# Distance products moved behind the next pair's last state sum, two corrections moved to GpSimd

**Profiler page.** One profiled execution on the slowest core, in us unless ns is written; L12 is line 12 of the kernel. 1 busy time (PEld: TensorE's weight loads), 2 busy tenths in 40 slices (PEclk: granted clock), 3 DMA queues, 4 the chain that ended last, 5 costly groups with the idle time before them and its releaser, 6 DMA issues. The chain is left out here.

```text
span 1349.0 us, 20322 instructions
## 1 busy us (share of the span) xinstructions
PE 978.7 (73%) x6561; PEld 895.4 (66%) x6561; DVE 910.0 (67%) x2069; ACT 561.1 (42%) x1247; POOL 659.3 (49%) x599
## 2 busy tenths in 40 slices
PE   3657877787878778477400587299999999999940
PEld 2556766676767667466400476199999999999940
DVE  2899999999999997588798687223333333333318
ACT  3667786868677764344200365012222222222200
POOL 5887868778787871100100077444343444544420
PEclk9799999999999999555555798599999999999985
DMA  7534465554646551123204011297888888899729
GB/s 220 181 123 153 149 175 159 149 180 137 180 147 185 164 169 43 28 40 55 65 0 125 16 56 56 56 328 263 269 269 282 290 295 289 299 305 305 265 72 352
DMA packets 163528, 232.58 MB, mean 172 GB/s; under 512 B 34380, under 2 KB 87996, under 8 KB 162656
## 3 DMA queue, kind: packets, MB, share of 16 engines
q1 hardware_dynamic: 145808, 207.79, 49.4%
q0 software_dynamic: 11280, 19.06, 4.3%
q10 hardware_dynamic: 6336, 4.44, 1.0%
HBM read 203.08 MB, written 23.95 MB: 168 GB/s over the span
## 5 line engine op out<-in xcount | busy, mean ns | idle before, releaser
L940 PE MATMUL st_y_ps<-ident,st_hc 128*128 128x128 f32 x2048 | 273.7, 291 | 113.2 <-DVE st_hc L525 113.2
L940 PEld LDWEIGHTS st_y_ps<-ident,st_hc 128*128 128x128 f32 x2048 | 255.6, 203 | 135.8 <-DVE st_hc L525 135.0
L408 POOL TENSOR_TENSOR st_u<-st_dx,codes 128x1024 f32<-128x1024 f32 x128 | 298.8, 2357 | 43.1 <-DVE st_h L517 42.5
L517 DVE TENSOR_TENSOR_SCAN st_h<-st_da,st_u 128x512 f32<-128x512 f32 x256 | 298.0, 1206 | 9.6 <-POOL st_u L408 9.6
L2079 PE MATMUL mo_h<-mo_xt,w 128*128 128x128 f32 (+17 forms) x2048 | 280.0, 288 | 1.9 <-DVE mo_xt L2176 1.9
L2079 PEld LDWEIGHTS mo_h<-mo_xt,w 128*128 128x128 f32 x2048 | 269.5, 192 | 6.3 <-issue 2.5
L2182 DVE TENSOR_TENSOR mo_inter<-mo_silu,mo_h 128x128 f32<-128x128 f32 (+17 forms) x256 | 77.9, 304 | 248.0 <-ACT mo_silu L2153 247.2
L682 ACT ACTIVATE st_da<-st_delta,st_a_neg 128x510 f32<-128x510 f32 x256 | 171.6, 685 | 67.0 <-DVE st_h L517 60.2
L2020 POOL DMA_INDIRECT outs<-mo_o,choice x95 | 93.4, 983 | 206.4 <-DVE mo_o L2193 192.9
L2153 ACT ACTIVATE mo_silu<-mo_h 128x128 f32<-128x128 f32 (+17 forms) x256 | 74.3, 290 | 284.5 <-PE mo_h L2079 284.5
L525 DVE TENSOR_TENSOR st_hc<-st_h,st_cps 128x1024 f32<-128x1024 f32 x128 | 152.9, 1196 | 0.0
(11 more groups left out here) (329 smaller groups left out, 1359.1 us busy)
## 6 DMA issues: line engine op xcount, KB each, us to landing
codes<-bc SPq DMA_DIRECT2D x256, 256.0 KB, 3.7
w<-in_L_ffn_w_dram SPq DMA_DIRECT2D x128, 512.0 KB, 5.0
wo<-in_L_ffn_wo_dram SPq DMA_DIRECT2D x64, 512.0 KB, 6.9
co_got<-outs SPq DMA_DIRECT2D x16, 512.0 KB, 6.0
wave<-dist SPq DMA_DIRECT2D x16, 274.0 KB
x<-in_x_dram SPq DMA_DIRECT2D x8, 512.0 KB, 8.9
st_cx<-in_ctx_dram SPq DMA_DIRECT2D x8, 512.0 KB, 4.1
dist<-st_dd SPq DMA_DIRECT2D x32, 128.0 KB, 3.0
```

The costliest lines, as they stand in the source:

```text
L408: nc.gpsimd.tensor_tensor(u_sb[k % URING][:, :, :], dx[p % 2][:, :, :], over_chunks(b_sb[k % BRING]), ALU.mult).then_inc(u_ok, 1)
L517: nc.vector.tensor_tensor_scan(h_sb[k % HRING][:, dh, :], da_ps[dh][:, :], u_sb[k % URING][:, dh, :], 0.0, ALU.mult, ALU.add).then_inc(h_o ...
L940: m = nc.tensor.matmul(y_ps[t // 2][:, t % 2, dh * P:(dh + 1) * P], hc_sb[k % RING][:, dh, t * P:(t + 1) * P], K.ident[:, :], start=False, ...
```

**Old kernel.**

- median of 3 runs: 1352.27 us
- the profiled execution's own time: 1350.92 us
- its span: 1349.0 us
- VectorE busy: 910.0 us, 67%
- TensorE matmul busy: 978.7 us, 73%
- GpSimd busy: 659.3 us, 49%
- ScalarE busy: 561.1 us, 42%
- VectorE scans (L517), 256 of them: 298.0 us, 1206 ns each, idle before them 9.6 us
- GpSimd's product with B (L408), 128 of them: 298.8 us, 2357 ns each

**Task.**

```python
delta = softplus((xn @ W_delta) @ W_dt + b_dt)      # xn = layernorm(x)
dA  = exp(delta[..., None] * A)                     # 16 states
dBx = delta[..., None] * Bm[:, :, None, :] * xn[..., None]
h = dA_t * h + dBx_t                                # a scan over the 256 tokens
y = einsum('bdn,bn->bd', h, C_t)
x = x + ys + D * xn
...
aa = sum(a * a)[:, None]; bb = sum(b * b)[None, :]  # a = ctx, b = layernorm(x)
Dist = sqrt(maximum(aa + bb - 2.0 * a @ b.T, 0.0))
```

**Patch.** The two operations `whole` and `lost` move from VectorE's slot 10 to GpSimd's slot 12; `lost` becomes a plain subtraction. TensorE's `products` stood ahead of the state sums of slots 14 and 15 and stand behind those of slot 15 and of slot 0 of the next pair. ScalarE's `take_d` moves from slots 15 and 0 to slots 0 and 1.

```diff
--- before.py
+++ after.py
@@ -380,6 +380,16 @@
             nc.gpsimd.affine_select(out=K.ident[:, :], in_=K.ident[:, :], compare_op=ALU.not_equal, fill=1.0, base=0,
                                     pattern=[[-1, P]], channel_multiplier=1).then_inc(raw, 1)
 
+            def whole(p):
+
+                pool.wait_ge(ez_ok, p + 1)
+                nc.gpsimd.tensor_scalar(az, ez, 1.0, -1.0, ALU.add, ALU.add).then_inc(whole_ok, 1)
+
+            def lost(p):
+
+                pool.wait_ge(whole_ok, p + 1)
+                nc.gpsimd.tensor_tensor(az, ez, az, ALU.subtract).then_inc(lost_ok, 1)
+
             def soft(p):
                 pool.wait_ge(lz_ok, p + 1)
                 pool.wait_ge(lost_ok, p + 1)
@@ -471,6 +481,9 @@
                 if n == 11 and real(p + 2):
                     newton(p + 2)
                     shift(p + 2)
+                if n == 12 and real(p + 1):
+                    whole(p + 1)
+                    lost(p + 1)
                 if n == 14 and real(p + 1):
                     soft(p + 1)
                 if n == 15 and real(p + 1):
@@ -496,17 +509,6 @@
                 for t in range(PTT):
                     m = nc.vector.bn_aggr(mv[p % 2][:, t, :], stats[:, t, :])
                 m.then_inc(mean_ok, 1)
-
-            def whole(p):
-
-                dve.wait_ge(ez_ok, p + 1)
-                nc.vector.tensor_scalar(az, ez, 1.0, -1.0, ALU.add, ALU.add).then_inc(whole_ok, 1)
-
-            def lost(p):
-
-                dve.wait_ge(whole_ok, p + 1)
-                nc.vector.scalar_tensor_tensor(out=az, in0=az, scalar=-1.0, in1=ez, op0=ALU.mult,
-                                               op1=ALU.add).then_inc(lost_ok, 1)
 
             def scans(k):
                 dve.wait_ge(u_ok, k + 1)
@@ -560,9 +562,6 @@
                     mean_d(p - 1)
                 if n == 6 and real(p + 2):
                     mean(p + 2)
-                if n == 10 and real(p + 1):
-                    whole(p + 1)
-                    lost(p + 1)
 
             p, u = LASTP, LASTP % 2
             add_y(p, 0)
@@ -764,9 +763,10 @@
                     decay(k + 1)
                     take_c(k + 1)
                 a, d = real(p + 1), real(p - 1)
-                if n == 0:
-                    if real(p - 2):
-                        take_d(p - 2, 1)
+                if n == 0 and real(p - 2):
+                    take_d(p - 2, 0)
+                if n == 1 and real(p - 2):
+                    take_d(p - 2, 1)
                 if n == 1 and a:
                     normalize(p + 1, 0)
                 if n == 2 and a:
@@ -817,9 +817,8 @@
                         squares(p, (0, 1))
                 if n == 14 and p == LASTP:
                     squares(p, (2, 3))
-                if n == 15 and d:
-                    take_d(p - 1, 0)
             p = LASTP
+            take_d(p - 1, 0)
             rough_scale_d(p)
             normalize_d(p, (0, 1))
             take_d(p - 1, 1)
@@ -964,12 +963,12 @@
                 if n >= 14 and p == LASTP:
                     total(p * N + n)
                     continue
-                if n == 14 and d:
-                    products(p - 1, 0)
-                if n == 15 and d:
-                    products(p - 1, 1)
                 if real(p):
                     total(p * N + n)
+                if n == 15 and d:
+                    products(p - 1, 0)
+                if n == 0 and real(p - 2):
+                    products(p - 2, 1)
 
             p = LASTP
             products(p - 1, 0)
```

**Outcome.** The kernel now needs 6.3% more time.

| | before | after |
|---|---|---|
| median | 1351.56 us (8 runs) | 1437.3 us (8 runs) |
| ratio after to before, 95% interval | | 1.0633 (1.062 to 1.0646) |
| span of the profiled run | 1349.0 us | 1434.7 us |
| VectorE's last row of additions to x in the state stage starts at | 524.62 us | 606.55 us |
| mean granted clock of TensorE, whole span | 0.866 | 0.836 |

The account below looks back on a forecast made before the run. VectorE works without a gap in the state stage, GpSimd nearly as late at pair turns. 1352 + 31 (GpSimd's chain) + 2 (before the first pair) + 19 (fourth scans) = 1404, less 2 for slack: 1402 us, range 1376 to 1414.

Parts of the forecast that it names:

- GpSimd's chain from the exponential's end to the next pair's first scan: At each turn of a pair, GpSimd's work was to take 21.2 us for 16.9, losing about 4.4 us, seven times.
- a pair's fourth scan behind its first: In six pairs, ScalarE's copies ahead of the decays were to bring the fourth scan to 18.0 us, before 14.8: 19 us.
- before the first pair: Ahead of the first pair of the state stage, 2 us more were to be lost.
- 2 taken off for slack: A little slack in the first pair was to take 2 us off the summed time of 1404 us.
- The terms of GpSimd's chain: Correction about 1.2 us, subtraction 2.35, two inputs 4.65, work formerly between 202.52 and 213.11 10.6, next pair's first input 2.35.
- One-input correction about 1.2 us: GpSimd's first correction after the softplus exponential, estimated at half of its 2.35 us addition.
- A pair's third scan starts 9.9 us after its first, and its fourth 18.0: With products and copies moved, the third scan stays near its former 9.7 us; the fourth comes 3.2 us later.
- The 1.68 us wait ahead of the addition to x goes: Distance products held the state sum back, costing 1.68 us ahead of the addition to x; moving them removes this.
- The 1.9 us of VectorE's work taken away: At each pair's turn, the 1.9 us taken off VectorE lie inside the 16.9 us between exponential and next scan.

**Why the prediction was wrong.**

The direction and the chain were right; the size was not: 1402 us was predicted, with 1414 as the upper end, and 1437.3 was measured. A turn is the passage from one pair of batches to the next, and a slot one of a pair's 16 states. The loss in microseconds, measured in the profiled runs:

| term | predicted | measured |
|---|---|---|
| GpSimd's chain from the exponential's end to the next pair's first scan, seven turns | 7 x 4.4 = 31 | 46.9 (6.8 a turn, 5.8 in the first) |
| a pair's fourth scan behind its first, six turns | 6 x 3.2 = 19 | 30.4 (3.8 to 5.9 a turn) |
| before the first pair | 2 | 2.9 |
| behind the state stage | 0 | 3.8 |
| whole kernel | 50, after 2 taken off for slack | 85.7 |

The other 1.7 us are spread over the turns. No run shows where the 3.8 us behind the state stage come from. The terms of GpSimd's chain give 4.3 us a turn and not 4.4, which changes little.

- **The main cause of the measured outcome** is the longer chain of GpSimd's work behind the exponential of the softplus, about 47 of the 85.7 us. GpSimd runs ahead of VectorE, and at slot 12 it has to stop for an exponential that ScalarE makes in its slot 10, with two state inputs behind it. Everything that it owes before the next pair, 23.7 us of work without a gap, then lies between the exponential and that pair's first scan, where 16.9 us passed before: 6.8 us in nearly each of seven turns. Moving only the two corrections made the kernel 58.7 us slower (1410.85 against 1352.19 us), 46.8 of them in this chain. That the order carries much of it, and not only the operations, is shown by putting the same two operations two slots later, behind those two inputs: the chain fell from 23.7 to 19.3 us and the kernel took 1402.44 instead of 1437.3 us, part of that perhaps through TensorE's shorter idle time (5.39 us for 6.22).
- **"One-input correction about 1.2 us": this term was mis-sized.** It was GpSimd's first correction, the two chained additions on one tensor of 128x1024. It took 3.66 us, three times the estimate, which I had made as half of an addition of two tensors; seven times the 2.46 us missing are 17 us. It took as long in the first of its eight times, while VectorE was idle. Without its second chained addition (which leaves out the rounding of 1 + e) it took 2.78 us and the kernel 1427.1 us. The other terms of GpSimd's chain held: 21.2 us predicted plus 2.46 is 23.7, as measured. The Trainium skill, GPSIMD Engine Reference, section 3.1 Elementwise — side-by-side cycle accounting, gives about 2.6 cycles per element for `tensor_tensor`; at the 1.2 GHz of its Specifications that is an estimate of 2.2 us for 1024 elements, and the trace, with 2.35, agrees. The same section has bodies of up to two operations bound by the ports at 1.03 cycles, an estimate of 0.9 us for 1024 elements; the measurement of this operation, 3.66 us, is four times that, and it decides.
- **A pair's third scan starts 9.9 us after its first, and its fourth 18.0: nearly right at full clock, wrong in this kernel.** This is with the products and ScalarE's copies of them in their new places. With the products moved alone the third and fourth scan came 10.1 and 17.6 us after the first, and the kernel took 1368.09 us, where the terms of the prediction for this part alone add up to 1371. In the changed kernel they came 13.0 and 20.55 us after it. The step that failed was to take the durations of matmuls from rows at full clock and add the two losses as if they were independent. GpSimd's delay left TensorE without work for 6.22 us; the granted clock fell to 0.50; the next state sum took 3.78 instead of 1.95 us and the first matmuls of the products 1.91 and 0.97 instead of 1.03 and 0.59, 3.1 us in this turn. Because the change had also put ScalarE's copies, and behind them the decays, in wait for exactly these matmuls, nearly all of the 3.1 us went to VectorE. With TensorE kept busy in that wait by 22 matmuls of no use, the clock stayed at 1.00, the fourth scan came 1.4 to 3.0 us earlier in each of the six turns, 14.2 in all, and the time fell from 1437.3 to 1420.1 us. The Trainium skill, TensorE: Matmul & The Clock Gate, section What's actually happening, says that the half-rate clock is the default and activity releases it; by that rule, the trace agrees.
- **The 1.68 us wait ahead of the addition to x goes: right, and worth nothing.** After the change it is 0.5 us in five of the six turns and nothing in the sixth. But the vector engine waits instead for the decay of the next scan, 2.07 us with the products moved alone.
- **The 1.9 us of VectorE's work taken away** were accounted rightly: they lie within a stretch that GpSimd now sets. VectorE's idle time before the scans rose by 107.9 us; 16.3 of that had stood ahead of the first correction before.

The two moves made apart cost 58.7 us (the corrections) and 15.9 us (the products), together 74.6 of 85.7. That the missing 11 are the slower matmuls in both parts' path fits the 17 us that the filling matmuls gave back, but is not shown: with the corrections moved alone the products already ran at the lower clock and their copies held decays back by 8.7 us, part of the 58.7.

**What to carry to other kernels.**

An engine with idle time is not free to take work at any point: count the work that it will owe between the moment its new operation can start and the next moment another engine needs it, and put the operation behind all that is due earlier. When a move makes TensorE wait longer than before (here 6.22 us), price what comes right after it also from rows at the lower clock, and look whether that stretch is on the path. And a wait that is removed from one engine by reordering another is gained only if the in-order queue of a third, here ScalarE, doesn't carry it to the same place.

**What the runs showed of the hardware.**

- GpSimd's tensor-with-scalar operation on 128x1024 float32 took 3.66 us with two chained additions and 2.78 with one, against 2.35 for an addition or product of two tensors of that size. VectorE had done the same two-addition operation in 0.69 us. All eight took 3.64 to 3.66 us, the first too, with VectorE idle. On 128x4 the form with two operations took 0.20 us and the form with one 0.23, so small rows of that operation say nothing about large ones.
- In a 6.22 us idle stretch the granted clock of TensorE fell from 0.98 to 0.50 while the engine was idle, stayed there through a state sum and part of the products, and made them 3.1 us longer in the turn shown; the six turns differed (1.4 to 3.0 us at the fourth scan). With the idle stretch cut to 1.33 us by 22 matmuls it stayed at 1.00.
